# Third and fourth layers' attention: rows and first heads between the last tiles and features, small products divided, weight tiles and banks in another order

### Which function is being tuned?

```python
# third layer: eight heads of 128, then relu, then one head of 768
def gat_layer(x, W, att_src, att_dst, bias, src, dst, heads, out_ch, concat):
    h = (x @ W.T).reshape(n, heads, out_ch)
    e = leaky_relu((h * att_src).sum(-1)[src] + (h * att_dst).sum(-1)[dst], 0.2)
    ex = exp(e - segment_max(e, dst)[dst])
    alpha = ex / (segment_sum(ex, dst)[dst] + EPS)
    return segment_sum(alpha[:, :, None] * h[src], dst) + bias
h = relu(gat_layer(x, W1, ..., heads=8, out_ch=128))
x = x + gat_layer(h, W2, ..., heads=1, out_ch=768)
...
# fourth layer: twelve heads of 64, one 64 x 64 matrix W for all of them, and W_res
ft = einsum('nhd,od->nho', hv, W)
a1, a2 = (ft * attn_l).sum(-1), (ft * attn_r).sum(-1)
w = exp(leaky_relu(a1[src] + a2[dst], 0.2) - max)
agg = segment_sum((w / denom[dst])[:, :, None] * ft[src], dst)
out = relu(agg + einsum('nhd,od->nho', hv, W_res))
```

### What was edited?

In the third layer TensorE puts the rows of the first four heads into PSUM ahead of the product of columns 512 for the second half, not within the last product of columns 768. VectorE takes head 0 before the dot products of columns 768 of the first half, and head 1 before those of the second; one weight tile is prepared between heads 0 and 2, and the next two after the attention. ScalarE loads the exponentials' table before columns 512 are copied, and copies columns 768 after head 1's exponentials. The second product's first two column groups swap their PSUM banks ((6, 7) and (4, 5)). In its third column group no tile is prepared ahead of the dot products; the two tiles go behind the single head's scores and behind its copy. The bias goes one column group earlier.

In the fourth layer the destination terms are divided: heads 0 and 1 (4 of the 24 instructions) between the rows of heads 0, 1 and of heads 2, 3; the others behind the first features. The features and residual products are divided into three pairs, the last of them at the second head, and so are their copies.

```diff
-        def pe_xl(name, t0, ln, first_rows):
+        def pe_xl(name, t0, ln, first_rows, rows_at=(768, 1, 3)):
...
                         half_turn(ln, 1, (7, 0, 1))
-                    if (c, m, k) == (768, 1, 3):
+                    if (c, m, k) == rows_at:
                         first_rows()
...
-        def gat_vec(g, evac, at=nothing, leaves=True):
+        def gat_vec(g, evac, at=nothing, leaves=True, there=None):
             n, H, C = g.name, g.H, g.C
...
                     V.wait_ge(pe, n + "tp", h - 3)
-                V.wait_ge(vec, n + "dots")
+                V.wait_ge(vec, *(there(h) if there else (n + "dots",)))
                 V.wait_ge(pool, "logs")
...
-        def one_vec(g):
+        def one_vec(g, at=nothing):
             n = g.name
...
                 with_logs(g, m, 0).then_inc(*vec(n + "z", m))
+            at(0)
             V.wait_ge(pe, n + "tp", 1)
             vec_copy(*half_of(g, 1), n + "pt", 1)
+            at(1)
...
-            pe_xl("g2xl", v1, "g2a", first_rows)
+            pe_xl("g2xl", v1, "g2a", first_rows, (512, 1, 0))
             turn[0] = 0
...
-            pe_lin8("g2xm", v2, range(3), lambda u, m: (act, "g2xm", u, m), hs_before("h2"), ((4, 5), (6, 7), (0, 1)), between)
+            pe_lin8("g2xm", v2, range(3), lambda u, m: (act, "g2xm", u, m), hs_before("h2"), ((6, 7), (4, 5), (0, 1)), between)
             one_rows(gat2b, 2)
...
         def l2gnn_act():
-            xl_act("g2xl", v1, g2xl)
+            feed_act(ahead(v1))
+            for c in (0, 256):
+                feed_act(ahead(v1 + c // 128 + 2))
+                xl_out("g2xl", g2xl, c)
             fetch("g2exp", ACT.Exp)
-            feed_act(ahead(v2 - 1))
...
                 if i == -1:
+                    xl_out("g2xl", g2xl, 512)
+                elif i == 0:
+                    feed_act(v2 + 1)
+                elif i == 1:
                     xl_out("g2xl", g2xl, 768)
...
             gat_act(gat2, at)
+            feed_act(ahead(v2 - 1))
             for k in range(0, 8, 2):
...
         def l2gnn_vec():
-            xl_vec(gat2, "g2xl", v1, ("g2as1", "g2ad1"))
+            count = []
+            rows1 = ("g2as1", "g2ad1")
+            feed_vec(ahead(v1))
+            for c, m in XL_AT:
+                if c < 768:
+                    xl_dots(gat2, "g2xl", m, c, rows1, count)
+                if m and c < 512:
+                    feed_vec(ahead(v1 + c // 128 + 2))
+
+            def at(i):
+                if i in (0, 1):
+                    if i:
+                        feed_vec(v2 + 1)
+                    xl_dots(gat2, "g2xl", i, 768, rows1, count)
+                    if i:
+                        V.wait_ge(vec)
+                        vec.also("g2a_rows")
+                        vec.also("g2a_dots")
...
-            feed_vec(ahead(v2 - 1))
-            gat_vec(gat2, None, nothing, False)
+            gat_vec(gat2, None, at, False, lambda h: ("g2xldots", 256, 1) if h < 4 else ("g2a_dots",))
             evac = scale_add(g2o, lambda m, c: row("g2b1")[:, c], 128, lambda: V.wait_ge(*row_sem("g2b1")))
...
                 h2_lower(2 * m)
+            feed_vec(ahead(v2 - 1))
             for k in (4, 6):
...
             for u in range(3):
-                lin8_feed(feed_vec, v2, [u])
+                if u < 2:
+                    lin8_feed(feed_vec, v2, [u])
                 for m in range(2):
                     one_dots(gat2b, "g2xm", m, u, ("g2as2", "g2ad2"), count)
-                if u == 1:
+                if u == 0:
                     V.wait_ge(*row_sem("g2b2"))
                     V.e.tensor_tensor(x3, x3, bcast2("g2b2"), ALU.add).then_inc(*vec("g2x"))
-            one_vec(gat2b)
+            one_vec(gat2b, lambda i: feed_vec(v2 + 10 + i))
             add = scale_add(x3, lambda m, c: x3[:, m, c], 768, lambda: V.wait_ge(vec, "g2x"))
...
             T.wait_ge(vec, "g3T", 4)
-            for h0 in (0, 2):
-                gat_rows(gat3, row_of, h0, h0 // 2)
-            b = bank_at(3, ("g3_ad",), (vec, "g3_dots"))
-            for m in range(2):
-                for k in range(6):
-                    ins = mm(b[:, 12 * m + 2 * k:12 * m + 2 * k + 2], [(XT[:, k, m * P:(m + 1) * P], VB[:, 4 * k + 1:4 * k + 4:2])])
-            ins.then_inc(*pe("g3_ad"))
+
+            def own(c, k0, k1, i):
+                b = bank_at(i, ("g3_ad", c), (vec, "g3_ad", c))
+                for m in range(2):
+                    for k in range(k0, k1):
+                        ins = mm(b[:, 12 * m + 2 * k:12 * m + 2 * k + 2], [(XT[:, k, m * P:(m + 1) * P], VB[:, 4 * k + 1:4 * k + 4:2])])
+                ins.then_inc(*pe("g3_ad", c))
+
+            def product(m, k0):
+                b = bank_at(2 + 3 * m + k0 // 2, ("ft", m, k0), (act, "ft", m, k0), (vec, "res", m, k0))
+                for k in (k0, k0 + 1):
+                    ins = mm(b[:, (k % 2) * 256:(k % 2) * 256 + 256], [(XT[:, k, m * P:(m + 1) * P], BD)])
+                ins.then_inc(*pe("ft", m, k0))
+
+            gat_rows(gat3, row_of, 0, 0)
+            own(0, 0, 1, 6)
+            gat_rows(gat3, row_of, 2, 1)
...
                     for m in range(2):
-                        for k in range(6):
-                            if k % 2 == 0:
-                                b = bank_at(2 + 3 * m + k // 2, ("ft", m, k), (act, "ft", m, k), (vec, "res", m, k))
-                            ins = mm(b[:, (k % 2) * 256:(k % 2) * 256 + 256], [(XT[:, k, m * P:(m + 1) * P], BD)])
-                            if k % 2:
-                                ins.then_inc(*pe("ft", m, k - 1))
-
-            gat_pe(gat3, row_of, lambda: T.wait_ge(act, "ft", 1, 4), features, ())
+                        product(m, 0)
+                    own(1, 1, 6, 7)
+                    for m in range(2):
+                        product(m, 2)
+                if i == 2:
+                    for m in range(2):
+                        product(m, 4)
+                if i in (2, 6, 10):
+                    T.wait_ge(act, "ft", 1, (i - 2) // 2)
+
+            gat_pe(gat3, row_of, nothing, features, ())
             turn[0] = 0
...
             def features(i):
-                if i == 0:
+                if 0 <= i < 3:
                     for m in range(2):
-                        for k in range(0, 6, 2):
-                            A.wait_ge(pe, "ft", m, k)
-                            A.wait_ge(vec, "f2d", 8, 512, 1)
-                            to, of = ft_part(m, k)
-                            act_copy(to[0], of[0], "ft", m, k)
+                        A.wait_ge(pe, "ft", m, 2 * i)
+                        A.wait_ge(vec, "f2d", 8, 512, 1)
+                        to, of = ft_part(m, 2 * i)
+                        act_copy(to[0], of[0], "ft", m, 2 * i)
...
                 vec_copy(XT[:, k:k + 2, :], two(ps("g3T", k)), "g3T", k)
-            V.wait_ge(pe, "g3_ad")
-            V.e.tensor_scalar(gat3.ad, ps("g3_ad")[:, 0:24].rearrange("p (m h) -> p m h", m=2), 0.8, None,
-                              ALU.mult).then_inc(*vec("g3_dots"))
+
+            def own(c, h0, h1):
+                V.wait_ge(pe, "g3_ad", c)
+                V.e.tensor_scalar(gat3.ad[:, :, h0:h1], ps("g3_ad", c)[:, 0:24].rearrange("p (m h) -> p m h", m=2)[:, :, h0:h1],
+                                  0.8, None, ALU.mult).then_inc(*vec("g3_ad", c))
+
+            own(0, 0, 2)
+            vec.also("g3_dots")
...
                         close(m, 0, 512)
+                if 1 <= i < 4:
+                    k = 2 * i - 2
+                    for m in range(2):
+                        V.wait_ge(act, "ft", m, k)
+                        to, of = ft_part(m, k)
+                        vec_copy(to[1], of[1], "res", m, k)
                 if i == 1:
-                    for m in range(2):
-                        for k in range(0, 6, 2):
-                            V.wait_ge(act, "ft", m, k)
-                            to, of = ft_part(m, k)
-                            vec_copy(to[1], of[1], "res", m, k)
+                    own(1, 2, 12)
+                    V.wait_ge(vec)
...
                 n = h1 - h0
```

### Where does the old version spend its time?

How to read it: one execution, slowest core, us unless ns; L and a number is a source line. 1 busy time by engine, 2 the same in 40 slices (tenths; PEclk the granted TensorE clock), 3 DMA queues, 4 the chain that set the end, 5 groups by cost and what they waited for, 6 DMA issues and landing times.

```text
span 1351.4 us, 24239 instructions
## 1 busy us (share of the span) xinstructions
PE 1295.8 (96%) x10072; PEld 1112.6 (82%) x10072; DVE 987.9 (73%) x1764; ACT 782.0 (58%) x1286; POOL 209.9 (16%) x105
## 2 busy tenths in 40 slices
PE   9999999999999989999899999889999999999898
PEld 8999533699734479789888998769999999987896
DVE  8775777865677778788887768767776677768655
ACT  3455888645688756566546565635455555437344
POOL 0210676300387500002101001010000000000100
PEclk9999999999999999999999999899999999999999
DMA  9276364146363335053363461434455555233200
GB/s 356 76 250 189 120 201 139 36 141 207 104 203 95 94 99 183 32 199 106 145 244 120 176 202 69 146 136 168 153 193 189 180 189 194 71 122 148 82 0 25
DMA packets 31120, 195.35 MB, mean 145 GB/s; under 512 B 4241, under 2 KB 4369, under 8 KB 15010
## 3 DMA queue, kind: packets, MB, share of 16 engines
q1 hardware_dynamic: 31010, 193.79, 41.9%
HBM read 183.55 MB, written 3.93 MB: 139 GB/s over the span
## 4 chain that ended last, share of the span: by engine, by line
PE 80%; DVE 11%; ACT 4%; POOL 3%; issue 1%; DMA 0%; DVEq 0%; SPq 0%; ACTq 0%
PE PS L370 61%; PE PS L1162 6%; PE PS L1171 6%; PE PS L375 3%; DVE WL L313 2%; POOL WK L1374 2%; PE PS L762 2%; POOL WL L320 1%; ACT WH L306 1%; DVE SM L634 1%; PE PS L1520 1%; DVE WK L2174 1%; DVE WK L2114 0%; PE PS L1508 0%; ACT PS L1241 0%
## 5 line engine op out<-in xcount | busy, mean ns | idle before, releaser
L313 DVE TENSOR_TENSOR WL<-w,WH 128x768 fp32r<-128x768 f32 x369 | 353.0, 968 | 155.6 <-ACT WH L306 153.9
L306 ACT ACTIVATE WH<-w 128x768 fp32r<-128x768 f32 x381 | 315.4, 840 | 237.7 <-PE PS L370 231.7
L370 PE MATMUL PS<-XS,WH 128*128 128x256 f32 x2256 | 406.9, 283 | 3.4 <-DVE XS L584 2.5
L370 PEld LDWEIGHTS PS<-XS,WH 128*128 128x128 f32 x2256 | 346.7, 188 | 8.2 <-issue 4.5
L370 PE MATMUL PS<-XS,WL 128*128 128x256 f32 x1128 | 317.4, 281 | 0.0
L370 PEld LDWEIGHTS PS<-XS,WL 128*128 128x128 f32 x1128 | 212.3, 188 | 0.0
L1299 DVE TENSOR_TENSOR WK<-PS,WK 128x1024 f32<-128x1024 f32 x128 | 156.6, 1223 | 55.5 <-ACT PS L1241 54.5
L1374 POOL TENSOR_TENSOR WK<-WK 128x1024 f32<-128x1024 f32 x64 | 152.9, 2394 | 200.1 <-ACT WK L1238 200.1
L370 PE MATMUL PS<-WH,GS 128*128 128x256 f32 x864 | 159.6, 283 | 4.8 <-issue 1.4
L1241 ACT ACTIVATE PS<-PS 128x1024 f32<-128x1024 f32 x128 | 129.4, 1011 | 34.4 <-PE PS L1162 34.3
L370 PEld LDWEIGHTS PS<-WH,GS 128*128 128x128 f32 x864 | 134.5, 188 | 7.5 <-issue 3.9
(11 more groups left out here) (290 smaller groups left out, 1996.3 us busy)
## 6 DMA issues: line engine op xcount, KB each, us to landing
w<-f2W_in SPq DMA_DIRECT2D x40, 1152.0 KB, 5.4
w<-Wrel_in SPq DMA_DIRECT2D x12, 1152.0 KB, 6.8
WK<-qrep_in SPq DMA_DIRECT2D x16, 768.0 KB, 5.5
w<-f1Wi_in SPq DMA_DIRECT2D x8, 1152.0 KB, 5.9
w<-f1Wo_in SPq DMA_DIRECT2D x8, 1152.0 KB, 5.1
w<-f3Wqkv_in SPq DMA_DIRECT2D x6, 1152.0 KB, 13.8
RT<-qg_rows SPq DMA_DIRECT2D x16, 384.0 KB, 6.2
RT<-AS SPq DMA_DIRECT2D x32, 192.0 KB, 6.6
```

What stands on the lines that cost most here:

```text
L306: A.e.activation(w_hi(i), w_raw(i), ACT.Copy).then_inc(*hi("w", i))
L313: V.e.tensor_tensor(w_lo(i), w_raw(i), w_hi(i), ALU.subtract).then_inc(*lo("w", i))
L370: ins = T.e.matmul(o, l, r, start=i == 0 and first, stop=i == n - 1 and last, skip_group_check=lint)
```

### How long did it take before?

| what | value |
|---|---|
| median of three runs | 1352.3 us |
| the profiled execution's own time | 1353.32 us |
| its span in the trace | 1351.4 us |
| TensorE busy | 1295.8 us (96%) |
| VectorE busy | 987.9 us (73%) |
| ScalarE busy | 782.0 us (58%) |
| 828 to 866 us (third layer, eight heads): TensorE, VectorE, ScalarE busy | 30.46, 32.57, 25.43 us of 38 |
| 866 to 903 us (third layer, second product and one head) | 32.16, 24.44, 13.11 us of 37 |
| 1209 to 1257 us (fourth layer) | 42.56, 39.11, 32.61 us of 48 |
| granted TensorE clock in these three stretches | 0.91, 0.91, 0.93 |

### Did it help?

About level: a run takes 0.35% less time than it did.

The changed kernel took 1347.8 us, the median of 20 runs (1345.5 to 1357.46), against 1353.8 us for the kernel before in 20 runs (1352.08 to 1361.34). The ratio is 0.9965, with a 95% interval of 0.9949 to 0.9981: 4.7 us less of 1353.8, where 4.3 us less was forecast. That ratio isn't the quotient of the two medians, which lie 6.0 us apart: 14 executions of the changed kernel took 1345.5 to 1349.61 us and six took 1353.93 to 1357.46, with none between, and its median falls into the lower group. So the gain is 4.7 us by the ratio and 6.0 us by the medians, and the interval covers 2.6 to 6.9 us.

The account below looks back on a forecast made before the run. Not TensorE but VectorE, passing the heads back to back with ScalarE close behind, was taken to set the pace in these stretches. Terms 2.3 + 1.0 + 0.3 + 0.7 = 4.3 us less gave 1348.0 us, range 1345.4 to 1350.6.

Parts of the forecast that it names:

- Heads of the third layer: Third layer, eight heads: two tiles and a wait leave VectorE's chain before head 0, rows' transposes enter; 1.83 + 1.54 - 1.04 = 2.3 us less.
- Start of the second product: Third layer: with banks 6 and 7, free earlier, the product waits only for its input's lower part; 1.0 us taken of 2.35.
- End of the second product: Third layer: the second product's end gains about 0.3 us, as a tile no longer delays the last dots.
- Fourth layer: Head 0 starts about 2.8 us earlier, but VectorE then waits between heads for late feature copies; 0.7 us kept.
- the forecast's strongest rival: Divided copies and late tiles put new waits between heads, above all in the fourth layer, giving everything back: 1353.0 us; no separate chance.

### Why was the prediction right?

The forecast was 4.3 us less, as a sum of four terms; 4.7 us less was measured (ratio 0.9965, interval 0.9949 to 0.9981). **The main cause is the third layer's part**: with it alone the kernel took 0.9967 and, in a second set of runs, 0.997 of the time before, 4.5 and 4.1 us less; with the fourth layer's part alone 1.0015, 2.0 us more. Within it VectorE gets through the eight heads 2.55 us sooner, since two weight tiles and a wait no longer stand ahead of head 0, and the second product starts 0.98 us sooner, since it begins on PSUM banks that were emptied earlier. Point by point:

- *Heads of the third layer, 2.3 us.* The forecast: two tiles (1.83 us) and a wait (1.54 us) leave VectorE's chain ahead of head 0, and 1.04 us of rows' transposes enter it. Measured: the last head's score came 2.55 us sooner after the first dot product (29.69 to 27.14 us) in every trace with the new order, and 2.64 us later again with the old order put back. Right, low by 0.25 us.
- *Start of the second product, 1.0 us.* The forecast: with other banks it waits for its input only. Measured: 0.98 us sooner after the last score, and with the banks swapped back 0.99 us later again, with the wait of 2.35 us returned. Right; the forecast took the 1.0 without working it out, though in the trace before the lower part of the input was ready at 865.08 us and the product started at 866.21.
- *End of the second product, 0.3 us.* No weight tile stands ahead of its last group's dots any more: set against the end of the last product's row they begin 0.15 us behind it before and 0.32 us ahead of it after, 0.47 us. Right, low by 0.17 us.
- *Fourth layer, 0.7 us.* The forecast: head 0 starts 2.8 us earlier and most of it goes into waits for features. It started 3.1 us earlier (the rows of two heads take 0.9 us, where 2.8 leaves them 0.5), and at full clock 0.32 us was left at the last score (33.75 against 34.07 us after the layer norm's scaling). New waits between the heads gave the rest back, as the forecast's strongest rival had it for the whole change; in the third layer they didn't come. The mechanism held, and even at full clock the size was half. Part of it is a wait of 1.5 us that the forecast hadn't: the last feature products use bank 4, the first head's sums use the same bank, and VectorE empties it only behind head 3. With a lower clock among the heads the last score came at 35.05 to 36.88 us in three of the five traces with this part, against 35.75 us in one of three without it, so the 0.32 us is not what every execution gets. By time the part isn't told from nothing: 0.9964 with it, 0.997 without, on one chip.
- *The clock, no term at all.* This is the step that was missing. In the trace before, TensorE's granted clock was 0.67 from 865 to 870 us, and the second product's first 12 products and the eight transposes behind them took 3.83 us in place of 2.29; with the rest of that stretch this cost about 1.6 us; in none of the eight traces with the third layer's change, whole or with its heads or banks put back, does that happen. The single head's sums lost in exchange: 16 instructions took 6.32 us before and 7.20 and 7.78 us in the two traces after, and that stretch grew by 0.75 and 1.1 us. Net 0.5 to 0.85 us gained by the third layer, which with the 0.25 and 0.17 us above makes its 3.6 us into 4.5 to 4.8.

So 4.3 came close to 4.7 partly by luck. Two errors work against each other: the fourth layer was given 0.4 us too much, and the third 0.9 to 1.2 us too little. By the stages at full clock in the fourth layer the change is worth 4.8 to 5.2 us, between the 4.7 of the ratio and the 6.0 of the medians. That 1347.8 us was measured where 1348.0 was forecast is luck too: the forecast started from 1352.3 us, the median of three runs, and 20 runs put that kernel at 1353.8.

TensorE's clock shows only its full and its half level in these traces: 256-column products start every 0.12 us or, in the stretches of lower clock, every 0.21 us. The Trainium skill, in "TensorE: Matmul & The Clock Gate", Part 1, states that the clock gate has two states, 1.2 and 2.4 GHz; the traces agree. The Trainium skill says of one kernel, in the section "A second HAM failure mode: psum-queue depth-cycling" of the same page, that brief idling between groups of products, as banks cycle, makes the gate swing. The attention stretches of the trace before, with waits of 0.3 to 4.7 us between small groups, do have granted clocks of 0.91 to 0.93. But one stretch in the second layer, 741 to 753 us, fell to 0.72 while TensorE was busy for 12.00 of 12 us, so idling isn't all that goes ahead of a fall here. What stands there are eight products that fill 8 of the 128 partitions: in five of the ten traces the clock fell within them or in the first microsecond behind them, in the other five it stayed full over the same code. That these products are the cause isn't shown.

What stays open: the kernel with the third layer's old order ahead of the heads took 1.0 of the time before, and the one with its old banks 0.9995, 2.4 and about 3 us more than their stages tell. Even their lowest times, 1350.41 and 1349.69 us, lie over 3 us above the changed kernel's (1345.5 and, in its second set, 1346.13). Their traces show lower clocks elsewhere, in code that is the same, and whether those come with the order or by chance isn't shown. The same holds for the 1.0015 of the fourth layer's part alone.

### What carries over to other kernels?

When engines pass heads to one another, count only what stands between the engine that sets the pace and its first head; preparing of later weights belongs behind the last head, where that engine waits anyway. Starting the first head 3 us sooner is worth little by itself (0.32 us here) if the work behind it (here 5.4 us of feature products) still has to be done before the third. Swap PSUM banks so that a product starts on those that were emptied first, and look, when a product is moved later, at who takes its bank next. Compare traces stage by stage from a fixed operation: stretches of lower clock (3.0 us ahead of the change, 1.1 and 1.2 us more than before in the fourth layer) hid a gain of 4.5 us in the profiled span. And look at all times of a kernel, not the median alone: where they fall into two groups, the median can stand in one of them.

### What did the runs show of the hardware?

- A stretch of half clock can come with TensorE busy throughout: 60 to 74 in place of 86 instructions from 741 to 753 us, in five of ten traces of the same code. It began within or just behind eight products over 8 partitions, which took 3.31 us in place of 2.84 in one of them, and went on through the dense products behind them.
- It costs nothing where the products are dummies: the 16 dummies behind the fourth layer's heads took 4.74 us in one execution of the changed kernel and 3.67 in another. In the second, TensorE then stood for 3.70 us, and the half clock fell on the transposes and first products of the next layer instead: 14.52 in place of 13.36 us from the last score to the start of the second half's lower parts.
- A product's start after a wait of 2.35 us was followed by half clock in two traces and by full clock in a third with the same wait. The wait just before doesn't tell which.
